# A long convolution by Toeplitz blocks, and the same convolution by one diagonal block and 64 complex states

**Trace summary.** How to read it: one execution, slowest core, us unless ns; L and a number is a source line. 1 busy time by engine, 2 the same in 40 slices (tenths; PEclk the granted TensorE clock), 3 DMA queues, 4 the chain that set the end, 5 groups by cost and what they waited for, 6 DMA issues and landing times.

```text
span 483.8 us, 9087 instructions
## 1 busy us (share of the span) xinstructions
PE 432.9 (89%) x2822; PEld 372.5 (77%) x2822; DVE 196.2 (41%) x525; ACT 109.0 (23%) x257; POOL 169.1 (35%) x213
## 2 busy tenths in 40 slices
PE   0369999999999999987799999999999999999991
PEld 0359999989888989965588888877888888877770
DVE  6934444433444435488323333333333333333330
ACT  3980000000000000071012222222322222222220
POOL 4633333222222110001754445235446334643322
PEclk9999999999999999998899999999999999999997
DMA  8978689998999999991789999899997797775550
GB/s 267 342 226 242 225 268 292 291 286 266 278 294 290 292 280 343 352 417 56 261 283 281 263 245 259 250 266 233 258 282 208 180 298 150 163 141 82 88 79 14
DMA packets 46491, 115.99 MB, mean 240 GB/s; under 512 B 10098, under 2 KB 25714, under 8 KB 46322
## 3 DMA queue, kind: packets, MB, share of 16 engines
q1 hardware_dynamic: 22834, 73.23, 45.8%
q0 software_dynamic: 12096, 33.58, 30.8%
q10 hardware_dynamic: 11520, 8.66, 6.6%
HBM read 93.63 MB, written 40.66 MB: 278 GB/s over the span
## 4 chain that ended last, share of the span: by engine, by line
PE 72%; DMA 11%; DVE 9%; issue 4%; ACT 1%; POOL 0%; SPq 0%; POOLq 0%; DVEq 0%; ACTq 0%
PE conv_ps L1217 25%; PE conv_ps L1068 21%; PE conv_ps L1236 14%; PE turn_ps L1226 7%; DMA arena<-k_rows 6%; DMA k_rows<-k_sb 4%; PE conv_ps L1175 2%; DVE tmp L677 1%; PE turn_ps L1079 1%; PE conv_ps L1243 1%; DVE angle L723 1%; DVE angle L727 1%; ACT arena L588 1%; DMA out<-arena,from_row 1%; DVE mask_t L880 1%
## 5 line engine op out<-in xcount | busy, mean ns | idle before, releaser
L1068 PE MATMUL conv_ps<-arena 128*128 128x256 f32 (+7 forms) x1024 | 156.6, 310 | 8.6 <-DMA arena<-k_rows 8.3
L1068 PEld LDWEIGHTS conv_ps<-arena 128*128 128x128 f32 x1024 | 148.9, 192 | 16.4 <-issue 8.4
L1217 PE MATMUL conv_ps<-arena,ys_t 128*128 x640 | 127.8, 353 | 1.9 <-ACT ys_t L624 1.0
L1217 PEld LDWEIGHTS conv_ps<-arena,ys_t 128*128 128x128 f32 x640 | 118.1, 190 | 13.5 <-issue 13.5
L473 POOL DMA_INDIRECT out<-arena,from_row x40 | 62.9, 1572 | 122.5 <-DMA out<-arena,from_row 62.1
L1236 PE MATMUL conv_ps<-arena,hid_t 112*128 x160 | 75.7, 595 | 1.0 <-DVE hid_t L1030 1.0
L782 DVE TENSOR_TENSOR arena<-conv_ps,mask_t 128x256 f32<-128x256 f32 x64 | 27.1, 424 | 90.6 <-PE conv_ps L1068 89.8
L1023 DVE TENSOR_TENSOR hid<-silu,conv_ps 128x112 f32<-128x112 f32 x40 | 10.9, 272 | 102.1 <-ACT silu L631 97.1
L1035 DVE TENSOR_SCALAR arena<-conv_ps,slot_weight 128x512 f32<-128x512 f32 x40 | 30.0, 751 | 43.0 <-PE conv_ps L1236 42.0
L403 POOL TENSOR_TENSOR am<-wave,cs_re 128x128 f32<-128x128 f32 x16 | 6.5, 406 | 106.3 <-ACT wave L538 103.3
L1236 PEld LDWEIGHTS conv_ps<-arena,hid_t 112*128 112x128 f32 x160 | 27.2, 190 | 21.3 <-issue 21.0
(11 more groups left out here) (177 smaller groups left out, 345.7 us busy)
## 6 DMA issues: line engine op xcount, KB each, us to landing
arena<-k_rows SPq DMA_DIRECT2D x64, 512.0 KB, 6.7
arena<-gu_t SPq DMA_DIRECT2D x16, 896.0 KB
y_rows<-y_blk ACTq DMA_DIRECT2D x64, 128.0 KB, 2.7
arena<-x_time SPq DMA_DIRECT2D x56, 128.0 KB, 5.8
arena<-d_t SPq DMA_DIRECT2D x16, 448.0 KB
arena<-x_time SPq DMA_DIRECT2D x2, 512.0 KB, 5.8
out<-arena,from_row POOLq DMA_INDIRECT x44
out<-ys SPq DMA_DIRECT2D x1, 512.0 KB, 7.2
```

What stands on the lines that cost most here:

```text
L1068: last = nc.tensor.matmul(conv_ps[:, h, d * B:C * B], toep[:, p, h, d * P:(d + 1) * P], u_t[:, p, h, 0:(C - d) * B], start=(d == 0), stop= ...
L1217: last = nc.tensor.matmul(gu_ps, ys_t[:, t % 2, c, :], flat[:, bass.ds(bufs[t] * WE + c * GU, GU)], start=(c == 0), stop=(c == C - 1))
```

**Timings so far.**

| | before |
|---|---|
| time, median of 3 runs | 481.79 us (479.02 to 487.96) |
| profiled execution: its own span | 483.8 us |
| TensorE matmuls busy | 432.9 us, 89% |
| VectorE busy | 196.2 us, 41% |
| ScalarE busy | 109.0 us, 23% |
| GpSimd busy | 169.1 us, 35% |
| DMA, 40 to 200 us of the span | 0.81 to 0.95 of the engines' time |
| memory read, written | 93.63 MB, 40.66 MB |

**Reference program.**

```python
# H = N = 64, L = 1024; A = -exp(log_A_real) + 1j * A_imag
dtA = A * exp(log_dt)[:, None]
Cs = Cc * (exp(dtA) - 1.0) / A
K = 2.0 * einsum('hn,hnl->hl', Cs, exp(dtA[:, :, None] * arange(L))).real
u_m = u * mask[:, None, :]                     # mask: time < length of the sequence
y = irfft(rfft(u_m, n=2*L) * rfft(K, n=2*L), n=2*L)[..., :L]
y = (y + u_m * D[:, None]) * mask[:, None, :]
...
logits = y @ gate_w.T                          # softmax, top 2 of 16, renormalised to w
h = silu(y @ g.T) * (y @ u.T)                  # per expert, 112 wide
out = x + einsum('bei,hei,be->bh', h, d_r, w)
```

**Patch.** The sequence of a channel is eight blocks of 128 steps. Only the block of distance 0 stays a Toeplitz matmul. What earlier blocks contribute goes through the 64 complex exponentials of the channel. A matmul sums each of the first seven blocks into 64 complex states (`feed`), VectorE combines these along the blocks by the recurrence z[j] = w[j] + lambda^128 z[j-1], as a tree over pairs of blocks in twelve instructions for two channels (`state_step`), and a matmul expands the states over the 128 steps of the next block (`from_state`). Two channels share the partitions, 64 states each, so these matmuls use half of the array's rows or columns. The matrices for them are made of the powers of the exponentials (`powers` and `mixes` on GpSimd, `make_into` on TensorE, `into_out` on ScalarE); the table of powers is made in three batches ahead of the loop. Of the kernel only the first 128 values are written to memory and read back (`kernel_row`, `load_toep`). Transfers of rows to memory move from ScalarE's queue to SyncE's, the copies of the logits and kernel rows from VectorE to ScalarE, and the first three experts' weights are loaded inside the loop. The loops are unrolled. The diff, cut to its core:

```diff
-LO = 32
-SEG = 3 * LO
-KROW = L + P
+PAIRS = H // 2
+NA, NB = 8, 16
+A_RE, A_NIM, B_IM, B_RE, B_NIM, LAM, LAM2, NS = 0, 8, 16, 32, 48, 64, 67, 70
+BATCHES = ((0, 4), (4, 12), (12, PAIRS))
+KROW = 2 * P
+GW = P + 1
+JS = C - 1
+RV, RG, RT, RZ, RU = 5, 4, 3, 3, 3
+LEAD = 3
...
+            def load_toep(g):
+
+                sp.wait_ge(k_stored[g % RT], 16 * (g // RT + 1))
+                sp.dma_start(toep[:, g % RT, :, :], bass.AP(k_rows, g * HG * KROW, [[1, P], [KROW, HG], [1, P]])
+                             ).then_inc(toep_in[g % RT], 16)
...
+            for g in range(2):
+                load_u(g)
+            sp.wait_ge(zero_made, 1)
+            sp.dma_start(k_rows.ap()[:, 0:P - 1], zero[:, 0:P - 1]).then_inc(pads_out, 16)
+            sp.wait_ge(ys_cleared, 1)
+            sp.dma_start(out[TOK:, :], ys[:, 0, :]).then_inc(spare_out, 16)
+            load_u(2)
+            for q in range(2):
+                copy_x(q)
+            for g in range(LEAD):
+                load_toep(g)
             for g in range(G):
-                p, i = g % 2, g // 2
-                sp.wait_ge(k_stored[p], 16 * (i + 1))
-                for h in range(HG):
-
-                    if g >= 2:
-                        sp.wait_ge(conv_done, (g - 2) * HG + h + 1)
-                        sp.dma_start(u_t[:, p, h, :], x_time[:, g * HG + h, :]).then_inc(toep_in[p][h], 16)
-                    sp.dma_start(toep[:, p, h, :], bass.AP(k_rows, (g * HG + h) * KROW, [[1, P], [1, L]])
-                                 ).then_inc(toep_in[p][h], 16)
-
-            for e in range(3):
-                load_expert(e)
-            for q in range(6, 8):
-                copy_x(q)
+                if g >= 1:
+                    rows_out(g - 1)
+                if g + LEAD < G:
+
+                    sp.wait_ge(conv_done, 2 * (g + LEAD - RT) + 2)
+                    load_u(g + LEAD)
+                    load_toep(g + LEAD)
+                if g < 6:
+                    copy_x(g + 2)
+                elif g < 9:
+                    load_expert(g - 6)
+            rows_out(G - 1)
...
+            def powers(g):
+
+                s = g % RV
+                pool.wait_ge(tab_made, 1 + sum(2 * g >= lo for lo, _ in BATCHES[1:]))
+                if g >= RV:
+                    pool.wait_ge(conv_done, 2 * (g - RV) + 2)
+                dim = [P, 2, NA, NB]
+                for r in range(2):
+                    q = 2 * g + r
+                    nc.gpsimd.tensor_tensor(
+                        v[:, s, r, :, :].rearrange("p x (a b) -> p x a b", a=NA),
+                        tab[:, q, A_RE:A_RE + NA].unsqueeze(1).unsqueeze(3).to_broadcast(dim),
+                        tab[:, q, B_RE:B_RE + 2 * NB].rearrange("p (x b) -> p x b", x=2).unsqueeze(2).to_broadcast(dim),
+                        ALU.mult).then_inc(v_steps, 1)
+                if g >= 1:
+                    pool.wait_ge(v_made, g)
+                for r in range(2):
+                    q = 2 * g + r
+                    nc.gpsimd.tensor_tensor(
+                        half_v[:, r, :, :, :],
+                        tab[:, q, A_NIM:A_NIM + NA].unsqueeze(1).unsqueeze(3).to_broadcast(dim),
+                        tab[:, q, B_IM:B_IM + 2 * NB].rearrange("p (x b) -> p x b", x=2).unsqueeze(2).to_broadcast(dim),
+                        ALU.mult).then_inc(v_steps, 1)
+                pool.wait_ge(v_steps, 4 * g + 4)
+                flat_v = v[:, s, :, :, :].rearrange("p r x n -> p (r x n)")
+                nc.gpsimd.tensor_tensor(flat_v, flat_v, half_v[:, :, :, :, :].rearrange("p r x a b -> p (r x a b)"),
+                                        ALU.add).then_inc(v_made, 1)
+
+            def mixes(g):
+
+                s = g % 2
+                pool.wait_ge(coef_made, 1)
+                if g >= 2:
+                    pool.wait_ge(into_done, g - 1)
+                dim = [P, 2 * 2, 2, N]
+                nc.gpsimd.tensor_tensor(
+                    mix[:, s, :, :, 0:P].rearrange("p r x (t n) -> p (r x) t n", t=2),
+                    in_coef[:, 2 * g:2 * g + 2, :].rearrange("p r (x t) -> p (r x) t", x=2).unsqueeze(3).to_broadcast(dim),
+                    ident2[:, :].unsqueeze(1).unsqueeze(1).to_broadcast(dim), ALU.mult).then_inc(mix_made, 1)
+                nc.gpsimd.tensor_copy(mix[:, s, :, :, P], k_coef[:, 2 * g:2 * g + 2, :]).then_inc(mix_made, 1)
...
+            def into_out(g):
+
+                act.wait_ge(into_done, g + 1)
+                if g >= RG:
+                    act.wait_ge(fed, 2 * (g - RG) + 2)
+                    act.wait_ge(k_done, g - RG + 1)
+                nc.scalar.copy(into[:, g % RG, :, :, :].rearrange("p r c n -> p c r n"),
+                               side_ps[:, :, 0:2 * GW].rearrange("p c (r n) -> p c r n", r=2)).then_inc(into_made, 1)
+
+            def fed_out(p):
+
+                act.wait_ge(fed, p + 1)
+                if p >= RZ:
+                    act.wait_ge(conv_done, p - RZ + 1)
+                nc.scalar.copy(state[:, p % RZ, 0:JS - 1, :], state_ps[:, p % 2, 0:(JS - 1) * 2 * B].rearrange(
+                    "p (j n) -> p j n", j=JS - 1)).then_inc(firsts_copied, 1)
+
+            def kernel_out(g):
+
+                act.wait_ge(k_done, g + 1)
+                if g >= RT:
+                    act.wait_ge(k_stored[g % RT], 16 * (g // RT))
+                nc.scalar.copy(k_sb[:, g % RT, 1:], k_ps[:, 1:]).then_inc(k_copied, 1)
+                nc.scalar.activation(k_sb[:, g % RT, 0:1], k_ps[:, 0:1], ACT.Identity, bias=skip_rows[:, g:g + 1]
+                                     ).then_inc(k_copied, 1)
+                act.wait_ge(k_copied, 2 * g + 2)
+                act.dma_start(bass.AP(k_rows, g * HG * KROW + P - 1, [[KROW, HG], [1, P]]), k_sb[:, g % RT, :]
+                              ).then_inc(k_stored[g % RT], 16)
+
+            def log_out(g):
+
+                act.wait_ge(logits_done, g + 1)
+                nc.scalar.copy(logits[:, g, :], logit_ps).then_inc(log_made, 1)
...
+            def state_step(p, n, out, a, rate, b, after):
+
+                if after:
+                    dve.wait_ge(state_steps, 12 * p + after)
+                vec.scalar_tensor_tensor(out, a, tab[:, p, rate:rate + 1], b, ALU.mult, ALU.add
+                                         ).then_inc(state_steps, 1)
+
+            RE, IM, BOTH = slice(0, B), slice(B, 2 * B), slice(0, 2 * B)
+            EVENS, ODDS, NEXT = slice(1, 6, 2), slice(2, 7, 2), slice(0, 5, 2)
+
+            def views(p):
+
+                return (state[:, p % RZ, :, :], mixed[:, p % 2, :, :],
+                        state_ps[:, p % 2, 0:JS * 2 * B].rearrange("p (j n) -> p j n", j=JS))
+
+            def pairs_summed(p):
+
+                z, m, w = views(p)
+                dve.wait_ge(firsts_copied, p + 1)
+                state_step(p, 1, m, w[:, NEXT, :], LAM, z[:, EVENS, :], 0)
+                state_step(p, 2, z[:, EVENS, RE], w[:, NEXT, IM], LAM + 2, m[:, :, RE], 1)
+                state_step(p, 3, z[:, EVENS, IM], w[:, NEXT, RE], LAM + 1, m[:, :, IM], 1)
+                state_step(p, 4, w[:, 1, :], z[:, 1, :], LAM2, z[:, 3, :], 3)
+                state_step(p, 5, z[:, 3, RE], z[:, 1, IM], LAM2 + 2, w[:, 1, RE], 4)
+                state_step(p, 6, z[:, 3, IM], z[:, 1, RE], LAM2 + 1, w[:, 1, IM], 4)
+
+            def last_even_begun(p):
+
+                z, m, w = views(p)
+                state_step(p, 7, w[:, 3, :], z[:, 3, :], LAM2, z[:, 5, :], 6)
+
+            def last_even(p):
+
+                z, m, w = views(p)
+                state_step(p, 8, z[:, 5, RE], z[:, 3, IM], LAM2 + 2, w[:, 3, RE], 7)
+                state_step(p, 9, z[:, 5, IM], z[:, 3, RE], LAM2 + 1, w[:, 3, IM], 7)
+                state_step(p, 10, w[:, ODDS, :], z[:, EVENS, :], LAM, w[:, ODDS, :], 9)
+
+            def odds(p):
+
+                z, m, w = views(p)
+                state_step(p, 11, z[:, ODDS, RE], z[:, EVENS, IM], LAM + 2, w[:, ODDS, RE], 10)
+                state_step(p, 12, z[:, ODDS, IM], z[:, EVENS, RE], LAM + 1, w[:, ODDS, IM], 10)
+
+            def outputs(p):
+
+                g, r = divmod(p, 2)
+                if g >= 2 and r == 0:
                     dve.wait_ge(gates_done, g - 1)
-                    dve.wait_ge(blocks_made, g - 1)
-                for h in range(HG):
-                    dve.wait_ge(conv_done, g * HG + h + 1)
-                    nc.vector.tensor_tensor(y_t[:, p, h, :, :],
-                                            conv_ps[:, h, 0:C * B].rearrange("p (c b) -> p c b", c=C),
-                                            mask_t[:, :, :], ALU.mult).then_inc(conv_read, 1)
-                    if between[h]:
-                        between[h]()
-
-            def block_rows(g, p, i, first):
-
-                dve.wait_ge(conv_read, g * HG + HG)
-                if not first:
-                    dve.wait_ge(y_stored[p], 64 * i)
-                nc.vector.transpose(y_blk[:, p, :, :].rearrange("p h n -> p (h n)"),
```

(190 more changed lines are left out.)

481 lines of the change are left out of this document (215 added, 266 removed).

**After the run.** Run time went down by 1.1%.

The changed kernel takes 479.4 us (median of 20 executions) against 486.3 us for the kernel before (20 executions): ratio 0.989, 95% interval 0.985 to 0.993. It is 1% faster; 2.4% was forecast (470 against 481.8), and 479.4 lies inside the range of 455 to 492. The 481.8 us were three executions of the same kernel before.

A forecast was written before the change was run, and what follows sets the result against it. VectorE was taken to become the convolution loop's limit, at 9.1 us a group. 482 us before, minus 19 in the loop, plus 5 at the start, gives 468; with stalls 470 us, range 455 to 492.

The forecast's parts named there:

- 2 us were set aside for stalls: Whole kernel: the sum of 468 us was raised to 470 for some stalls between engines.
- TensorE no longer sets the pace: Convolution loop: with most Toeplitz columns removed, TensorE needs 8.4 us a group at most, likely 7; VectorE becomes the limit.
- half-array matmuls overlap: Convolution loop, TensorE: matmuls in different array tiles pair, so 4,616 half-array columns a group take 5.0 us, not 9.9.
- the strongest way to a slower end: Convolution loop: half-array matmuls don't overlap, TensorE needs up to 13.3 us a group, 213 us against 171, 529 in all.
- VectorE sets it: Convolution loop: masking 0.7 us, transposing 0.6, twelve recurrence steps 3.2; a pair of channels 4.5, a group 9.1.
- The forecast loop of 152 us: Convolution loop: sixteen groups at 146 us plus about 6 of router work, 152 against 171, 19 us less.
- 6 us of router work: Convolution loop: about 6 us of router work no longer hides and adds to the groups' 146 us.
- The loop before: Convolution before the change: runs from 33.48 to 204.93 us, 16 groups at 10.7 us, paced by TensorE.
- The start costs some 5 us more: Before the first block: more coefficients, a first table batch and the input matrices add some 5 us.

**Why the prediction was right about the loop and wrong about the start.**

**What decided the outcome.** The loop gained what was forecast, and more, but the start gave 17.1 us of its 24.3 back. It was priced at 5 us. The chip's time fell by 1.1% (ratio 0.989), not by 2.4%. That 479.4 us lie not far from the forecast 470 is in part luck: the loop's end before the change was read 5 us too early, the ranking gained 1.8 us unforecast, and 2 us were set aside for stalls, all of which cover part of the 12 us that the start was short.

**TensorE no longer sets the pace: right.** The forecast was that half-array matmuls overlap and a group needs 7 to 8.4 us of TensorE. With nine of the twelve recurrence steps left out, TensorE ran nearly without a pause at 7.78 us a group. Eight half-array instructions of 224 columns take 1.0 us; the strongest way to a slower end, no overlap and 529 us, did not occur. In a test row, sixteen instructions on one half took 3.4 us and sixteen that alternated 2.3, at the same granted clock (0.50). The Trainium skill states (TensorEngine Tiling (Array Packing), section Key Properties) that different tiles can load weights and multiply in parallel; the trace agrees.

**VectorE sets it: right, and well sized.** 9.1 us a group were forecast from 0.7 for the mask, 0.6 for the transpose and 3.2 for twelve steps a pair; 9.24 were measured. Leaving nine of the twelve steps out cut the time by 24 us, to 455.5 us. The forecast loop of 152 us took 152.4, and its 6 us of router work were 6.1: the four pairs that have it take that much more than 4.40 us. Inside a pair two errors cancel. Without GpSimd's hold-ups the steps' durations add up to 3.6 us (forecast 3.2) and the pair's to 5.0, but neighbours overlap by 0.6, so that a pair takes 4.40.

**The loop before: misread by 5 us.** The forecast ended it at 204.9 us, where the second of the last group's four channels ends; its last masked output ends at 210.2. So the loop gained 24.3 us and not 19. This error was on the favourable side, and ranking gained 1.8 us more that weren't forecast. Loading the first experts' weights behind the loop instead of inside it left that stretch as it was, so the early load isn't its cause; the cause wasn't isolated.

**"The start costs some 5 us more": the step that failed.** It named the additions (more coefficients, a first table batch, the input matrices) but drew no engine's queue and no wait between engines. The start costs 17.1 us up to the first direct block: 50.6 us instead of 33.5. Work on VectorE and work on GpSimd make it up, each holding the other up, and the runs took them apart only in part.
- VectorE's instructions for the coefficients are held up by GpSimd's long ones. An instruction of 32 elements that takes 0.19 us took 2.45, 2.51 and 1.84 us, each until GpSimd's instruction ended, and the coefficients were ready at 24.8 us. With GpSimd's clearing and its two products of 1,400 elements out of the way they were ready at 18.7. Moving the clearing alone, one instruction, made them ready at 23.3 and brought the last output of the convolution 3.2 us forward.
- Behind the coefficients GpSimd makes the powers for each group, and input matrix, copy and feed hang on each. Undisturbed that is 4.8 us a group. The first four groups took 4.8, 6.1, 8.1 and 6.2 us, 6 us more in all, and the longest ran beside VectorE's work on the table's third batch. With the clearing late and the two products moved behind the third group, the first masked output came 7 us earlier and the last not at all: the 5 us of the products now stood in this chain, and the fourth group's powers took 8.2 us.
- Relieving one engine lengthens the wait for the other. With 6 us of VectorE's table work left out, the convolution ended only 1.8 us earlier, and VectorE waited 6.0 us for TensorE in one place. With the products off GpSimd, it ended 1.5 us earlier, and the third group's powers took GpSimd 9.5 us beside the table work that VectorE then had. (Both compare with the kernel that has the late clearing alone.)
- With both products off GpSimd, the clearing late, a first batch of six pairs and the first direct block ahead of the third input matrix, the convolution ended 6.6 us earlier than in the changed kernel, and the kernel took 472.8 us, 0.972 of the kernel before. So 6.6 of the 12 us that the forecast missed were avoidable hold-ups and order. The first direct block came 15 us earlier in it, so the 17.1 us are no measure of what could be saved: part of the work on the first pairs' states now stands ahead of that block. The other 5 us were not taken apart: the powers of the first groups, the table on VectorE and TensorE at 1.2 GHz there all lie in them. Useless matmuls in TensorE's pauses brought nothing (476.8 us against 476.3), but TensorE was back at the lower level (granted clock 0.50) when it made the input matrix that VectorE then waited for, so the clock's share stays open.

**A cost in the loop that wasn't forecast.** A recurrence step of 64 elements with both inputs in SBUF takes 0.29 us while GpSimd is idle and 0.41 on average while it works, four times a group. A pair of channels takes 4.40 us without, and 4.62 on average with (4.40 and 4.83 in turn); twelve pairs are longer by 0.43 us, 5 us in all. Leaving out GpSimd's powers did not make the loop faster (9.41 us a group): the one product of 1.04 us that was left met a step of 64 elements in every group and held it up by 0.6 us. The forecast's 9.1 us lie above the 8.8 us without hold-ups, so this cost is hidden in a sum that came out right. Giving GpSimd the mask of every second pair took 0.68 us a group off VectorE and shortened a group by 0.09 only; longer steps of 64 elements explain 0.28 of the difference, the rest is open.

**What to carry to other kernels.**

When work moves to an engine that then becomes the limit, price what that engine does before the loop too, and draw the chain of the first two or three groups engine by engine; adding up the new instructions isn't enough. Look there for long instructions of VectorE and GpSimd side by side, in either direction: moving one from the one engine to the other may only turn the hold-up round. Before giving VectorE's work to GpSimd, look at whether VectorE's instructions of that stretch have two inputs in SBUF: what is taken off one engine can come back as a hold-up. A long GpSimd instruction such as a clearing belongs where VectorE isn't on the path.

**What the runs showed of the hardware.**

A VectorE instruction with its inputs in SBUF that overlapped a GpSimd one ended with it, so it waited for the end and not for a share: 0.91 us instead of 0.29 beside a product of 1.04 us, 2.45 instead of 0.19 beside one of 1,400 elements, and 1.84 beside a clearing of 3,072 elements, which reads nothing. Steps with an input in PSUM (243 and 423 ns) and the mask (0.68 us) were the same length with GpSimd busy or idle. It goes the other way too: GpSimd's two powers of 256 elements took 3.15 us instead of 1.20 while VectorE worked on the table's third batch. The Trainium skill states (SBUF — State Buffer, section SBUF: two separate sides) that the two engines share a port pair under an exclusive lock, taken by VectorE instructions in a two-port mode or, against a GpSimd instruction that reads SBUF, with two SBUF inputs. These rows agree with it on VectorE's side. The instruction beside the clearing has one SBUF input, and no row shows its mode. On GpSimd's side the longer rows fit it, but they don't end together with single VectorE instructions as clearly.

Half-array matmuls overlapped although two in a row used the same half (1.03 us for eight either way), but eight in a row on one half did not (3.4 us against 2.3 for sixteen that alternated).
